# Where the shared expert's eight groups run in the two top-4 layers

**Trace summary.** One profiled execution on the slowest core, in us unless ns is written; L12 is line 12 of the kernel. 1 busy time (PEld: TensorE's weight loads), 2 busy tenths in 40 slices (PEclk: granted clock), 3 DMA queues, 4 the chain that ended last, 5 costly groups with the idle time before them and its releaser, 6 DMA issues.

```text
span 2089.8 us, 40759 instructions
## 1 busy us (share of the span) xinstructions
PE 1214.9 (58%) x14169; PEld 853.6 (41%) x14201; DVE 1361.1 (65%) x3132; ACT 906.6 (43%) x1285; POOL 999.7 (48%) x1051
## 2 busy tenths in 40 slices
PE   2077377775267316577643548777775166667662
PEld 1066355554256302466631214444443124566520
DVE  6666558888556795244565669988997953445553
ACT  3254246654144303234322238878886132333321
POOL 0713225443413336554556427666763265545564
PEclk9999579987589658789976755555555587988775
DMA  4522124330112101344531100000000013445312
GB/s 161 201 63 67 56 69 142 126 112 2 43 56 73 31 20 44 114 145 151 153 104 41 33 11 2 2 2 2 2 2 1 16 45 103 161 135 150 118 47 73
DMA packets 101736, 150.56 MB, mean 72 GB/s; under 512 B 22624, under 2 KB 56032, under 8 KB 100320
## 3 DMA queue, kind: packets, MB, share of 16 engines
q1 hardware_dynamic: 81120, 106.77, 15.6%
q0 software_dynamic: 20480, 41.98, 6.9%
HBM read 74.16 MB, written 74.45 MB: 71 GB/s over the span
## 4 chain that ended last, share of the span: by engine, by line
DVE 22%; PE 17%; issue 17%; POOL 15%; DMA 11%; ACT 7%; another core or an unknown queue 6%; SPq 5%; DVEq 0%; ACTq 0%; POOLq 0%
POOL slots_top L635 10%; DMA slots_top<-XH,ROW 6%; POOL AREA L986 4%; PE PS L297 3%; PE PS L299 3%; SPq L1180 3%; PE PS L298 2%; ACT AREA L929 2%; DVE AREA L957 2%; PE PS L1624 2%; DVE X L1006 2%; DVE AREA L405 2%; DVE AREA L1790 2%; PE PS L1640 1%
## 5 line engine op out<-in xcount | busy, mean ns | idle before, releaser
L986 POOL DMA_INDIRECT AREA<-results_top,ROW x320 | 315.6, 986 | 407.2 <-DMA results_top<-AREA 166.4
L635 POOL DMA_INDIRECT slots_top<-XH,ROW x320 | 331.2, 1035 | 358.0 <-DVE ROW L589 180.5
L961 DVE TENSOR_TENSOR AREA<-AREA 128x512 f16<-128x512 f32 (+1 forms) x144 | 125.9, 874 | 122.9 <-ACT AREA L929 97.8
L1585 POOL TENSOR_TENSOR AREA<-AREA 128x1024 f16<-128x1024 f32 x64 | 151.4, 2365 | 92.1 <-ACT AREA L1725 91.9
L929 ACT ACTIVATE AREA<-AREA 128x512 f16<-128x512 f32 (+1 forms) x144 | 111.2, 772 | 171.2 <-DVE AREA L953 78.3
L1814 DVE TENSOR_REDUCE AREA<-PS 128x4 f32<-128x1024 f32 x128 | 156.1, 1219 | 31.1 <-PE PS L1612 30.4
L1718 ACT ACTIVATE AREA<-PS,AREA 128x1024 f32<-128x1024 f32 x128 | 142.6, 1114 | 54.1 <-PE PS L1624 54.1
L1211 POOL TENSOR_TENSOR AREA<-AREA 128x1536 f16<-128x1536 f32 x32 | 99.2, 3099 | 126.8 <-ACT AREA L1390 126.6
L833 PE MATMUL PS<-IDH,AREA 128*128 128x128 f16 x960 | 88.0, 234 | 109.1 <-DMA AREA<-slots_top 89.9
L953 DVE SCALAR_TENSOR_TENSOR AREA<-PS,AREA 128x512 f32<-128x512 f32 x96 | 66.2, 689 | 120.5 <-ACT AREA L921 91.4
L942 DVE COPY AREA<-PS 128x1024 f16<-128x1024 f16 (+1 forms) x144 | 85.9, 596 | 83.1 <-remote 30.1
(11 more groups left out here) (290 smaller groups left out, 4789.2 us busy)
## 6 DMA issues: line engine op xcount, KB each, us to landing
AREA<-slots_top SPq DMA_DIRECT2D x96, 256.0 KB
results_top<-AREA SPq DMA_DIRECT2D x96, 256.0 KB
slots_top<-ZERO SPq DMA_DIRECT2D x48, 256.0 KB, 2.4
AREA<-slots_top SPq DMA_DIRECT2D x48, 128.0 KB
results_top<-AREA SPq DMA_DIRECT2D x48, 128.0 KB
AREA<-query_rows SPq DMA_DIRECT2D x96, 64.0 KB, 2.0
slots_top<-XH,ROW POOLq DMA_INDIRECT x320
AREA<-results_top,ROW POOLq DMA_INDIRECT x320
```

The lines of the kernel that those rows point to most:

```text
L635: nc.gpsimd.indirect_dma_start(out=L.xs[q], out_offset=bass.IndirectOffsetOnAxis(ap=ROW[:, n:n + 1], axis=0), in_=XH[:, t * 2 * D:(t + 1) ...
L961: nc.vector.tensor_tensor(HH[1][:, v, :HCOL], HF[:, v, :HCOL], HH[0][:, v, :HCOL], ALU.subtract).then_inc(bl_lo.sem, 1)
L986: nc.gpsimd.indirect_dma_start(out=YG[:, g % 2, c * D:(c + 1) * D], out_offset=None, in_=L.ys[g * GT // L.tiles], in_offset=bass.IndirectO ...
L1585: nc.gpsimd.tensor_tensor(PB1[1][:, g, :], PF1[:, g, :], PB1[0][:, g, :], ALU.subtract).then_inc(b_plo[1].sem, 1)
```

**Timings so far.**

- median of 3 runs: 2081.9 us (2079.29 to 2089.42)
- profiled execution: 2091.5 us, span 2089.8 us
- TensorE / VectorE / ScalarE / GpSimd busy: 58% / 65% / 43% / 48%
- sends, L635 (320 in all, 256 of them in the top-4 layers): 331.2 us busy, mean 1035 ns
- gathers, L986 (320 in all, 256 in the top-4 layers): 315.6 us busy, mean 986 ns
- chain that ended last: GpSimd / DMA: 15% / 11%

**Task.**

```python
flat = layernorm(x)
scores = softmax(flat @ router_w.T + router_bias)          # 32 experts
topk_scores, topk_idx = top_k(scores, 4); topk_scores /= topk_scores.sum(-1)
h = silu(flat @ gate_w[e].T) * (flat @ up_w[e].T)          # e: the 4 chosen experts, hidden 128
out = sum_k topk_scores[k] * (h @ down_w[e].T)
out += (silu(flat @ sgate_w.T) * (flat @ sup_w.T)) @ sdown_w.T   # the shared expert, hidden 512
x = x + 0.5 * out
```

**Modification.** All eight shared groups run while GpSimd sends, ahead of the block steps; none is left for the stretch after them. The normalization of the next layer, which was laid between the late groups, now stands alone there (tail_tensor, tail_scalar, combine_vector). In combine_pool the wait in the middle of each group of 16 gathers is left out for groups 4 to 7; groups 0 to 3 keep theirs after every four. The rest of the diff only changes the calls (shared_scalar(act, 0) becomes shared_scalar(act), shared_scalar(act, 1, k) becomes tail_scalar(act, k), and so for TensorE).

```diff
--- before.py
+++ after.py
@@ -642,17 +642,13 @@
 
-        def shared_groups(eng, half, group):
-
-            first = half * NG // 2
-            group(first)
-            with eng.Fori(first + 1, first + NG // 2) as g:
+        def shared_groups(eng, group):
+
+            group(0)
+            with eng.Fori(1, NG) as g:
                 group(g)
 
-        TAIL = [([0], []), ([1], [2]), ([3], [4]), ([5], [])]
-        TAIL_END = [6, 7]
-
-        def shared_tensor(pe, half, k=None):
+        def shared_tensor(pe):
             pe.wait_ge(*w_lo.at(len(splits)))
             pe.wait_ge(*rt_tab.at(L1.parts))
 
@@ -680,33 +676,25 @@
                 ins.then_inc(sh_y.sem, 1)
 
             def group(g):
-                later = not is_static(g) or g % (NG // 2) != 0
+                later = not is_static(g)
                 for j in range(SC):
                     up(g, j)
                     if j == 1 and later:
                         down(g - 1)
                 if later:
                     turned(g - 1)
-            if half == 0:
-                shared_groups(pe, 0, group)
-                down(NG // 2 - 1)
-                turned(NG // 2 - 1)
-                return
-            pe.wait_ge(*bl_y.at(L1.steps))
+            shared_groups(pe, group)
+            down(NG - 1)
+            turned(NG - 1)
+
+        def tail_tensor(pe, k):
             if k:
                 ln_base(k)
-            for i, (early, late) in enumerate(TAIL):
-                group(NG // 2 + i)
-                if k:
-                    for g in early + late:
-                        ln_transpose(pe, g, 5)
-            down(NG - 1)
-            turned(NG - 1)
-            if k:
-                for g in TAIL_END:
+                pe.wait_ge(*bl_y.at(L1.steps))
+                for g in range(NG):
                     ln_transpose(pe, g, 5)
 
-        def shared_scalar(act, half, k=None):
+        def shared_scalar(act):
             def columns(g):
                 wait(act, sh_t, g + 1)
                 wait(act, sh_y, g)
@@ -715,7 +703,7 @@
             def group(g):
                 for j in range(SC):
                     n = g * SC + j
-                    if j == 3 and (not is_static(g) or g % (NG // 2) != 0):
+                    if j == 3 and not is_static(g):
                         columns(g - 1)
                     act.wait_ge(*sh_gu.at(n + 1))
                     wait(act, sh_h, n - 1)
@@ -725,29 +713,14 @@
                     wait(act, sh_t, g)
                     nc.scalar.activation(HH[0][:, 0, j * GC:(j + 1) * GC], HF[:, j % 2, :GC], ACT.Copy
                                          ).then_inc(sh_hi.sem, 1)
-            if half == 0:
-                shared_groups(act, 0, group)
-                columns(NG // 2 - 1)
-                return
-            act.wait_ge(*bl_lo.at(L1.steps))
+            shared_groups(act, group)
+            columns(NG - 1)
+
+        def tail_scalar(act, k):
             if k:
                 ln_base(k)
-            for i, (early, late) in enumerate(TAIL):
-                if k:
-                    for g in early:
-                        ln_half(act, g)
-                group(NG // 2 + i)
-                if k:
-                    for g in early:
-                        ln_copy(act, g, 5)
-                    for g in late:
-                        ln_half(act, g)
-                        ln_copy(act, g, 5)
-            columns(NG - 1)
-            if k:
-                for g in TAIL_END:
+                for g in range(NG):
                     ln_half(act, g)
-                for g in TAIL_END:
                     ln_copy(act, g, 5)
 
         def shared_add(dve, g):
@@ -769,13 +742,13 @@
                 nc.vector.tensor_tensor(HH[1][:, 0, j * GC:(j + 1) * GC], HF[:, j % 2, :GC],
                                         HH[0][:, 0, j * GC:(j + 1) * GC], ALU.subtract
                                         ).then_inc(sh_lo.sem, 1)
-            if not is_static(g) or g % (NG // 2) != 0:
+            if not is_static(g):
                 shared_add(dve, g - 1)
 
         def shared_vector(dve):
 
-            shared_groups(dve, 0, lambda g: shared_group_vector(dve, g))
-            shared_add(dve, NG // 2 - 1)
+            shared_groups(dve, lambda g: shared_group_vector(dve, g))
+            shared_add(dve, NG - 1)
 
@@ -987,7 +960,7 @@
                         out=YG[:, g % 2, c * D:(c + 1) * D], out_offset=None, in_=L.ys[g * GT // L.tiles],
                         in_offset=bass.IndirectOffsetOnAxis(ap=ROW[:, g * GK + c:g * GK + c + 1], axis=0)
                     ).then_inc(cb_got[g % 2].sem, 16)
-                    if c % 4 == 3 and (g < NG // 2 or c % 8 == 7 and c < GK - 1):
+                    if c % 4 == 3 and g < NG // 2:
                         pool.wait_ge(*cb_got[g % 2].at(16 * (g // 2 * GK + c + 1)))
 
         def combine_group(dve, L, g, last):
@@ -1039,32 +1012,17 @@
                 return
             if k:
                 scales(0, NT // 2)
-            for i, (early, late) in enumerate(TAIL):
-                g = NG // 2 + i
+                for g in range(0, NG // 2, 2):
+                    for n in (g, g + 1):
+                        ln_center(dve, n)
+                    for n in (g, g + 1):
+                        ln_rest(dve, n)
+            for g in range(NG // 2, NG):
+                combine_group(dve, L, g, last)
                 if k:
-                    for n in early:
-                        ln_center(dve, n)
-                shared_group_vector(dve, g)
-                if k:
-                    for n in early:
-                        ln_rest(dve, n)
-                if i > 0:
-                    combine_group(dve, L, g - 1, last)
-                    if k:
-                        scales((g - 1) * GT, g * GT)
-                if k:
-                    for n in late:
-                        ln_center(dve, n)
-                        ln_rest(dve, n)
-            shared_add(dve, NG - 1)
-            if k:
-                ln_center(dve, NG - 2)
-            combine_group(dve, L, NG - 1, last)
-            if k:
-                scales((NG - 1) * GT, NT)
-                ln_rest(dve, NG - 2)
-                ln_center(dve, NG - 1)
-                ln_rest(dve, NG - 1)
+                    scales(g * GT, (g + 1) * GT)
+                    ln_center(dve, g)
+                    ln_rest(dve, g)
 
         def combine_scalar(act, k):
             ln_base(k)
...
```

More of the change, by code:

```diff
@@ L1963, in run @@
                         act.wait_ge(*rt_row.at(L.parts))
-                        shared_scalar(act, 0)
+                        shared_scalar(act)
                     blocks_scalar(act, L)
                     if L is L1:
-                        shared_scalar(act, 1, k)
+                        tail_scalar(act, k)
                     else:
@@ L2024, in run @@
                     if L is L1:
-                        shared_tensor(pe, 0)
+                        shared_tensor(pe)
                     blocks_tensor(pe, L)
                     if L is L1:
-                        shared_tensor(pe, 1, k)
+                        tail_tensor(pe, k)
                     else:
```

**Outcome.** The edit cost 0.65% of the run time.

The changed kernel takes 2105.7 us (median of 27 runs), the kernel before, run beside it, 2091.0 us (27 runs). The ratio is 1.0065, with a 95% interval of 1.0044 to 1.0085: slower by 0.65%, or 13.6 us on 2091.0 us. The medians lie 14.6 us apart; the ratio leaves out one slow execution of the changed kernel (2121.35 us). Single executions of either kernel spread over 32 to 33 us, so the ratio is what counts. The profiled execution took 2106.0 us.

A forecast was written before the change was run, and what follows sets the result against it. It saw each top-4 layer as a relay of sends, blocks and gathers, with gathers setting the end. Its terms, 72 - 26 - 29 = +17 us, less 3 for unslowed sends, gave 2096 us, range 2079 to 2111.

The forecast's parts named there:

- three stages: Top-4 layers, both together: 72 us added ahead of the blocks, 26 us back in the middle, 29 us back in the tails.
- The term of 3 us: Sends at the start of a layer: 3 us taken off because no block traffic slows them at first.
- The delay ahead of the blocks: Before the first block step: four groups cost 47 us, idle VectorE absorbs nearly 11.45; blocks start 36 us later a layer.
- The part given back in the middle: Between first block step and first gather: later blocks find the sends over, giving back 13 us a layer, 26 in all.
- a stop of the blocks before the second part: Between part one and part two: blocks waiting for the second part's sends, about 10 us, would no longer wait.
- faster steps: End of part one: the last eight or so block steps run unshared after the sends, a few us faster.
- The tail: After the blocks: gathers set the end; fewer GpSimd waits save 21 us in the first layer, 8 us in the second.
- keep up with gathers issued without a pause: Tail: VectorE, freed from the shared work, should keep up with GpSimd's 20 us of issue per group.
- the omission: Tail of each layer: four mid-group waits of 1.85 us on GpSimd removed, counted as time saved.

**Why the prediction was right in its sum, and where its steps missed.**

**Main cause.** The change makes the kernel 13.6 us slower because the four shared groups that it puts ahead of the blocks delay them by 36 us in each of the two layers, more than the later stages give back. The run that computes only the four groups ahead and none behind shows it: it takes 0.9873 of the kernel before (-26 us, from the two tails) and 40 us less than the changed kernel, from which it differs only in leaving out the four groups moved ahead. So those four groups cost 40 us net, and the tails give 26 us. That 40 - 26 = 14 us equals the measured 13.6 us is no second proof, as both differences share that run; the traces add up apart from it, to 72.6 us of delay, less 30.5 us by the first gather, plus 0.7 us up to the gather of group 4, less 25.3 us in the tails, which is 17.5 us, and -3 us between and before the layers.

**The sum was right, and partly by luck.** The prediction was +14 us, 2096 us on the 2081.9 us known then (+17 from its three stages, less 3 for sends that no block traffic slows at first). The stages came to +17.5 us because a middle of 30.5 us where 26 was forecast and tails of 25.3 us where 29 was forecast offset each other. The term of 3 us is not shown: from first to last send it is 0.7 and 2.0 us less in the changed kernel, while two runs with the same code up to there differ by more (199.0 us in the first layer of the changed kernel, 203.8 us with the mid-group waits kept); and the -3 us in the traces lie outside the two layers' stages.

**The delay ahead of the blocks (predicted 36 us a layer) was right.** The traces show the first block step 36.2 and 36.4 us later, counted from the first send, and VectorE goes from the last shared add (888.31 us) to the first block copy (889.08 us) without a pause. The forecast took 47 us for four groups from the first layer and an idle time of 11.45 us from the last. In the first layer it is 49.3 us for the four groups and 13.22 us idle, in the last 47.7 and 11.45 us, so each layer gives 36 us by itself.

**The part given back in the middle (predicted 13 us a layer) was right in size, but not for its main reason.** By the first gather the shift is down to 22.7 and 19.4 us, so 13.5 and 17.0 us came back. The forecast put about 10 us of each layer on a stop of the blocks before the second part that would vanish, and a few us on faster steps. In the kernel before, the stop (TensorE waiting 8.38 us for the slots) is in the last layer only, and it is worth little: the stretch from the first block step to the first gather took 120.2 us there and 117.4 us in the first layer, without it. With the moved groups left out, stops of 12.0 and 14.4 us stood in the two layers, and the stretch took 118.7 and 121.9 us. Yet the first layer got 13.5 us back. What both layers have is faster steps: once the sends are over and GpSimd is idle (for 37.6 and 37.5 us before the first gather, where it was 14.2 and 16.2 us), the blocks made 277 and 294 products in 20 us, against 220 and 250 in the kernel before. How much of that comes from the quiet queues and how much from the granted clock (1.00 against 1.00 in the first layer, 1.00 against 0.92 in the last) is open.

**The tail (predicted 21 us in the first layer and 8 us in the last, from six and four waits taken away from GpSimd) came out at 16.3 and 9.0 us, and its reasons hold only for the last layer.** There GpSimd issues gathers almost end to end, 82 us for the 64 instead of 91, and the four mid-group waits are worth 5.9 us: with them kept the tail was 94.4 us long instead of 88.5. In the first layer the step failed. The forecast had the gathers set the end and booked all 21 us on GpSimd; its 64 gathers became only 4.9 us shorter (95.7 us instead of 100.6), and the other 11.4 us of the 16.3 came after the last gather, where VectorE no longer had shared work ahead of its last adds (6.5 us instead of 17.9). It also said that VectorE, freed of the shared work, would keep up with gathers issued without a pause. It did not: GpSimd waited 14.13 us for VectorE's add of group 5, because ScalarE's copy at 1138.62 us came after 11 us of idle time, ahead of VectorE's add of group 4, and then a chain of 19 small VectorE operations, 3.4 to 3.9 us long for the other groups of the same layer, took 24.0 us. With the waits kept, the chain took 4.3 us, GpSimd never waited for VectorE, and the first layer's tail was 7 us shorter (95.1 us against 102.2), in one trace of each.

**What each half of the change is worth.** Moving the shared groups with the mid-group waits kept: ratio 1.0038 (1.0004 to 1.0073), +8 us. Leaving out the waits in the kernel before alone: 1.0128 (1.0085 to 1.0172), +27 us, of which the traces show 21 us in the first layer's tail and 4.5 us in the last's. So the omission that the prediction booked as a gain of about 15 us is a loss where the shared groups stand beside the gathers, and its effect is not distinguishable from nothing once they are gone from there (1.0065 against 1.0038, intervals overlapping). The tails' gain comes from the emptied stage in the first layer and mostly from the waits in the last: comparing the two kernels that both keep the waits, it is 118.6 - 95.1 = 23.5 us in the first layer and 97.5 - 94.4 = 3.1 us in the last.

**Open.** How gathers in a row hold up the other engines is not settled. The held engines wait for nothing that the profile names ("remote", "issue"), sometimes for 8 to 20 us at once, sometimes 1.2 us before each of a row of operations. Late code is one candidate, since these stages run straight through new instructions. The instruction queue q8 moved 83 packets and 1.36 MB in the changed kernel, 16 KB each. The Trainium skill, page "Runtime: NRT & Kernel Launch", section "Instruction fetch mechanics", says that every engine's sequencer fetches its own program over a DMA queue in blocks of 16 KiB, and that this is mostly hidden; the packet size agrees. The trace of the changed kernel speaks against late code: its two instruction queues moved one packet between 1113 and 1200 us, at 1152 us, while ScalarE's waits of 11 and 21 us ended at 1138.62 and 1161.02 us and the slow chain ran from 1149 to 1173 us. Late semaphore updates (the signals by which one operation releases the next) are the other candidate. They fit the slow chain, in which the operations that wait for a signal come 1.4 us apart while one that waits for none follows after 0.09 us; no run tests them.

**What to carry to other kernels.**

Work moved into the shadow of a transfer is free only up to the slack that the trace shows there (here 11 to 13 us of the 47 to 49 us moved); beyond it, price the delay through the next stages, since later stages can give part of it back (here 14 to 17 us of 36). Do not book a wait of a DMA-issuing engine as a gain because it lies in that engine's row: try its removal alone, as it may cost more elsewhere than it gives (here 27 us where about 15 us of gain was expected of it). In the changed kernel's last tail, where the issuing engine is nearly alone, the removal gave 5.9 us; in the first tail, with a chain of small dependent operations beside it, the tail was 7 us longer.

**What the runs showed of the hardware.**

- Leaving out one 1.9 us pause per 16 indirect gathers in half of the groups made the kernel before 1.28% slower (27 us). In its first layer, gathers issued 1.25 us apart without a pause go with longer waits of ScalarE, VectorE and TensorE for nothing that the profile names (at one line of each: ScalarE 26.1 us instead of 10.1, VectorE 19.5 instead of 2.9, TensorE's weight loads 29.5 instead of 13.2). In its last layer such waits of ScalarE are no shorter with the pauses (up to 14.4 us) than without (up to 9.6 us).
- In the first layer's tail the first late group's chain of 19 dependent VectorE operations took 24.0 and 25.4 us in the changed kernel and in the one with groups 4 to 7 left out, both without the pause. It took 3.5 and 4.3 us in the kernel before and in the changed kernel with the pauses kept, but also 3.5 us in the kernel before without them: what is slowed differs from kernel to kernel. The slow chain went on for 6 us after the last of 48 gathers in a row.
- A gather's row on GpSimd is mostly 0.94 to 0.95 us whether or not the others are held up, so the row does not show the effect. The Trainium skill, page "Perfetto Trace Analysis", section "DMA Instruction — SWDGE (GPSIMD)", says that such a row ends when the descriptors are written, not when the data has landed; the trace agrees, as a wait for the landing takes a further 1.8 to 1.9 us in the rows shown.
